# Which queue fills which quarter of a buffer, and in what order

**Trace summary.** How to read it: one execution, slowest core, us unless ns; L and a number is a source line. 1 busy time by engine, 2 the same in 40 slices (tenths; PEclk the granted TensorE clock), 3 DMA queues, 4 the chain that set the end, 5 groups by cost and what they waited for, 6 DMA issues and landing times.

```text
span 1221.1 us, 12440 instructions
## 1 busy us (share of the span) xinstructions
PE 984.9 (81%) x3328; PEld 652.6 (53%) x3328; DVE 986.4 (81%) x1317; ACT 604.0 (49%) x1149; POOL 724.7 (59%) x310
## 2 busy tenths in 40 slices
PE   5446597998879978996899978996889978987880
PEld 4424354764556645663566546663566546654560
DVE  4899996789788888599868989589877989699804
ACT  5765434363626463455616463354626463454525
POOL 0042767685667747585748756686748756685710
PEclk9667998999889988999889988898889988997985
DMA  9997999999999999999999999899999999999300
GB/s 194 214 182 144 200 236 307 203 265 278 274 243 251 287 253 270 191 288 255 296 193 256 291 253 266 175 289 256 303 194 246 290 252 272 227 289 250 81 0 17
DMA packets 283905, 281.87 MB, mean 231 GB/s; under 512 B 8784, under 2 KB 279760, under 8 KB 283856
## 3 DMA queue, kind: packets, MB, share of 16 engines
q1 hardware_dynamic: 151008, 145.77, 51.8%
q10 hardware_dynamic: 132848, 135.61, 46.7%
HBM read 277.15 MB, written 4.19 MB: 230 GB/s over the span
## 4 chain that ended last, share of the span: by engine, by line
DVE 32%; issue 22%; DMA 13%; POOL 13%; PE 13%; ACT 6%; SPq 1%; ACTq 1%; POOLq 0%; DVEq 0%
POOL a_low L819 13%; DMA a_in<-adj 12%; DVE a_in L317 12%; PE psum L846 4%; PE psum L861 2%; DVE y_rows L526 2%; DVE L_exact L462 2%; PE psum L863 2%; PE psum L862 2%; DVE a_low L325 2%; PE psum L913 2%; ACT y_rows L764 2%; DVE side L524 2%; ACT v_sqT L645 1%; DVE pair_numbers L343 1%
## 5 line engine op out<-in xcount | busy, mean ns | idle before, releaser
L819 POOL TENSOR_TENSOR a_low<-a_in,a_high 128x1024 fp32r<-128x1024 f32 x304 | 724.0, 2414 | 448.5 <-ACT a_high L617 448.5
L317 DVE STREAM_TRANSPOSE a_in<-a_in 128x2048 f32<-128x2048 f32 x256 | 572.3, 2283 | 133.7 <-DMA a_in<-adj 133.2
L861 PE MATMUL psum<-a_high,L_high 128*128 128x512 f32 x640 | 310.6, 485 | 180.0 <-POOL a_low L819 115.3
L617 ACT ACTIVATE a_high<-a_in 128x1024 fp32r<-128x1024 f32 x320 | 323.7, 1052 | 251.0 <-PE psum L863 190.2
L846 PE MATMUL psum<-a_in,L_whole 128*128 128x512 f32 x768 | 351.2, 602 | 0.0
L862 PE MATMUL psum<-a_low,L_high 128*128 128x512 f32 x640 | 278.2, 435 | 0.0
L863 PE MATMUL psum<-a_high,L_low 128*128 128x512 f32 x640 | 278.1, 435 | 0.0
L861 PEld LDWEIGHTS psum<-a_high,L_high 128*128 128x128 f32 x640 | 134.3, 210 | 267.7 <-POOL a_low L819 123.2
L846 PEld LDWEIGHTS psum<-a_in,L_whole 128*128 128x128 f32 x768 | 147.1, 194 | 152.5 <-issue 145.7
L862 PEld LDWEIGHTS psum<-a_low,L_high 128*128 128x128 f32 x640 | 135.9, 212 | 37.7 <-issue 10.8
L863 PEld LDWEIGHTS psum<-a_high,L_low 128*128 128x128 f32 x640 | 134.7, 210 | 36.2
(11 more groups left out here) (149 smaller groups left out, 704.6 us busy)
## 6 DMA issues: line engine op xcount, KB each, us to landing
a_in<-adj SPq DMA_DIRECT2D x270, 512.0 KB, 12.5
a_in<-adj ACTq DMA_DIRECT2D x242, 512.0 KB, 10.6
x_all<-x SPq DMA_DIRECT2D x16, 256.0 KB, 6.2
x_rows<-x ACTq DMA_DIRECT2D x8, 512.0 KB, 10.2
out<-y_rows ACTq DMA_DIRECT2D x8, 512.0 KB, 5.7
w_embed<-embed ACTq DMA_DIRECT2D x1, 64.0 KB, 3.0
b_embed<-embed_bias ACTq DMA_DIRECT2D x1, 64.0 KB, 5.3
b_layer<-layer_bias ACTq DMA_DIRECT2D x1, 64.0 KB, 6.3
```

Source lines behind the costliest of these rows:

```text
L317: v.transpose(unit, unit).then_inc(unit_turned, 1)
L617: a.activation(a_high[:, high], a_in[place(j, w)[0]][:, :, cols], ACT.Copy)\
L819: g.tensor_tensor(a_low[slot][:, :, cols], a_in[slot][:, :, cols], a_high[:, high].bitcast(F32), ALU.subtract)\
L861: t_e.matmul(bank, L_high[:, tile, :], high, start=first, stop=False)
```

**Starting point.**

| | us |
|---|---|
| median of 3 runs | 1223.65 |
| the profiled execution, its own time | 1222.95 |
| its span in the profile | 1221.1 |
| VectorE busy | 986.4 (81%) |
| TensorE busy | 984.9 (81%) |
| GpSimd busy | 724.7 (59%) |
| ScalarE busy | 604.0 (49%) |
| DMA, 281.87 MB | 231 GB/s over the span |

**Computes.**

```python
h = h_mul(x, embed)                     # exp_map_zero(log_map_zero(x) @ embed)
h = h_add(h, embed_bias[None, :])
neigh = exp_map_zero(adj @ log_map_zero(h))
out = h_mul(jnp.concatenate((x, neigh), axis=1), layer)
out = h_add(out, layer_bias[None, :])
return _layernorm(x + out)
```

**Patch.** Two constants change: the quadrants that each queue fills, and the order in which each issues them. The first fills of the buffers (all four quadrants from SP, in the order 0 to 3) stay as they are.

```diff
-QUADS_OF_SP = (0, 1)
-QUADS_OF_ACT = (2, 3)
+QUADS_OF_SP = (0, 2)
+QUADS_OF_ACT = (3, 1)
```

**Forecast.** The prediction took a loop of refill, landing, turning and reuse, not one engine, to bound the kernel. With no byte, issue or wait changed and both transfer rates kept, 0 us on the path gave 1223 us, between 1202 and 1250.

**After the run.** The edit cost 5.4% of the run time.

The changed kernel takes 1291.45 us, the median of 4 runs (1285.39 to 1301.14), beside 1225.45 us before (now 4 runs, 1223.48 to 1227.71). The ratio is 1.0545, with a 95% interval from 1.0476 to 1.0615. The profiled execution took 1291.21 us, with a span of 1289.4 us.

The account below looks back on a forecast made before the run.

Parts of the forecast that it names:

- transfers, landing, turning and reuse form a loop held by no single engine: Buffer refill waits for TensorE's use, VectorE's turning for four landed quadrants; VectorE waited 133.7 us beside 572.3 us of turning.
- the rate has two levels, about 345 and 209 GB/s: Transfers: about 345 GB/s while both queues have work, about 209 GB/s while one works almost alone; steady mean 253 GB/s.
- The estimate that both queues overlap a third of the time: Steady stretch: share of time with both queues working, taken from the mean rate as (253-209)/(345-209) = 0.32.
- the lower level belongs to the queue or to the quadrant written: Condition for two queues writing different quadrants to keep 345 GB/s after the change; a lone queue was expected to stay at 209.
- the sum is 0: Path of the whole kernel: no byte, issue or wait added or removed, so 0 us change and 1223 us.
- The way to a slower end: Queues meeting in one half of the partitions fall from 345 to 209 GB/s: near 1252 us; slower by over 0.5%: 0.28.
- the prediction's own sum: Of 123 MB moved in overlap, a quarter meets: 31 MB take 148 us instead of 90, half of 58 us hidden.
- The way to a faster end: A lone queue gains 5% on 209 GB/s by alternating, partly hidden: about 1205 us; faster by over 0.5%: 0.26.

**Why the prediction was wrong.**

The prediction was no change, 1223 us, within 1202 to 1250, with a chance of 0.28 for slower by over 0.5%; the kernel took 1291.45 us, 5.45% more (4.76% to 6.15%). The main cause: the transfers into one half of the partitions (0 to 63, or 64 to 127) share one rate of about 210 GB/s, whoever issues them. Before, once the buffers had been filled for the first time, SP wrote only partitions 0 to 63 and ScalarE only 64 to 127, and two working queues made 344 GB/s at the median. After, both were in one half for 43% of the steady stretch (150 to 1100 us), at 213 GB/s together. VectorE's wait for landings went from 133.2 to 265.6 us.

- That transfers, landing, turning and reuse form a loop held by no single engine: it held. The turn of a unit on VectorE took 2287 ns after and 2283 before, a low part on GpSimd 2412 and 2414 ns, and yet the loop slowed, with the transfers.
- That the rate has two levels, about 345 and 209 GB/s: it held, and both levels are seen in the changed kernel too. The estimate that both queues overlap a third of the time was somewhat low; sorted by packets it is 40%.
- That the lower level belongs to the queue or to the quadrant written, so that two queues in different quadrants keep the high level: this is the step that failed. It was put as a condition, and the sum and the range rest on it. The profile before could not tell a queue from a half, because each queue kept to one half. With each transfer spread over all 128 partitions (a kernel that computes another product), one queue almost alone ran at 347 GB/s, so the level is not the queue's. In the changed kernel SP refills quadrants 0 and 2 and ScalarE 3 and 1, never the same one, and still they made 213 GB/s together in one half, so it is not the quadrant's.
- That the sum is 0 because no byte, issue or wait is added: the premise held (281.87 MB and 283905 packets in both), the conclusion did not. The change moved which transfers run at the same time, which no count of bytes shows.
- The way to a slower end that was named, two queues that meet in one half, is what happened. It was given 1252 us, just beyond the end of the stated range, from the guess that a quarter of the overlapped bytes would meet. Of the time in which both queues worked, 43 of 74 parts were in one half, 58%; in bytes that is about 51%, an estimate from the shares and the median rates, (43 x 213)/(43 x 213 + 31 x 287). With a half of the bytes in place of a quarter, the prediction's own sum gives 58 us more and 1281 us, also an estimate. That share is the larger part of what this way's price missed, by this estimate.
- The way to a faster end, that a lone queue gains by alternating its halves, was priced at 5% on the rate. With one queue at work the median rate was 217 GB/s after and 209 before, 4% more, so at most this small gain is there. But one queue worked alone for only 21% of the time after, where it was 53% before, and the loss with both queues at work outweighed it.

The Trainium skill, "SBUF — State Buffer", section "Door 1: The DMA port swizzle", says that partitions 0 to 31 and 0 to 63 reach the same 8 of 16 ports, about 218 GB/s at most, and that 64 to 127 reach the other 8. The trace agrees: medians of 209 to 217 GB/s where one queue works or two are in one half. The section "Can I just issue two DMAs to hit both halves?" of the same page answers no, with only 6% gained by two concurrent transfers. Here the measurement says otherwise: SP's queue in one half and ScalarE's in the other made 344 GB/s, where one queue made 209, and the measurement decides.

Four runs on the same chip separate the cause. With the halves kept as before and the quarters of `adj` read in the new order, the kernel took 1223.54 us; with the old reads and the new halves, 1301.24 us. So the order of the reads costs nothing that can be measured, and the loss comes with the halves written. With only ScalarE's order turned, 1223.19 us; with both queues alternating in the same order, 1291.75 us. So opposite order neither costs nor protects.

Open: why the old reads with the new halves came out at 1.064, a little above the changed kernel's 1.0545; the two intervals overlap slightly, and its queues were both in one half for 49% of the time, beside 43%, which goes the same way. Not shown by a run of its own is also how the two queues come to stay in one half for long, as from 570 to 600 us. That two queues that meet there both slow down and so stay together longer is argued from the rates. Why two queues in different halves made 287 GB/s in the changed kernel and 344 before is open too. Why some small operations of VectorE are recorded as shorter in the changed kernel was not looked into.

**What to carry to other kernels.**

When two queues fill a buffer by parts of its partitions, give each queue one half (0 to 63, 64 to 127) and keep it there: alternating between the halves cost 5.45% here, in either order. Better, where the layout allows, is a transfer that covers all 128 partitions, since then even a queue that works alone ran at about 347 GB/s and not 209. The kernel that did so took 1153.08 us beside 1224.83, but computed another product, so that a correct kernel keeps this gain is not shown. When a profile shows two rates, ask what else is split the same way as the queues before putting a rate down to a queue.

**What the runs showed of the hardware.**

- A queue that writes one quadrant of 32 partitions at a time moves about 209 GB/s, with the transfer engines recorded as busy for nine tenths of the time or more. Two queues in one half make 211 to 215 GB/s together, and two that each keep to a half of their own 344. So the busy share of the transfer engines is no sign that they move what they can: it was at nine tenths or more in windows of both kernels, at 209 and at 345 GB/s.
- One queue whose transfers cover all 128 partitions kept 347 GB/s over 10 us, with 3.08 of the 3.46 MB.
- The order in which four column quarters of `adj`, 8 KB apart in a row of 32 KB, are read made no difference that could be measured (1223.54 us beside 1223.63).
